# Local attention in five chunks of 448 and 384 queries, with borders in the middle of key tiles

**Trace summary.** The page is one execution under the profiler, slowest core; times in us unless marked ns, Lnnn a source line. Parts: engine busy times, 40 slices in busy tenths (PEclk is TensorE's granted clock), DMA queues, the critical chain, the costliest instruction groups (busy, mean ns, idle before and its releaser), DMA issues.

```text
span 593.2 us, 7817 instructions; the slowest of 8 cores (592.5 to 593.2 us)
## 1 busy us (share of the span) xinstructions
PE 583.0 (98%) x3012; PEld 283.2 (48%) x3012; DVE 163.3 (28%) x272; ACT 138.7 (23%) x239; POOL 70.3 (12%) x111
## 2 busy tenths in 40 slices
PE   6899999999999999999999999999999999999998
PEld 5754474544444444444444444444444444444444
DVE  5678044443003021211212030303121221203033
ACT  2565550100330302122120303030212112130300
POOL 8034000796200000000000000000000000000000
PEclk9999999999999999999999999999999999999999
DMA  8995768740592002804500072090000000212034
GB/s 174 253 319 108 93 122 101 117 69 0 73 174 38 0 2 27 101 15 53 90 1 0 1 97 46 2 141 1 2 0 1 0 1 1 90 54 106 36 124 161
DMA packets 26420, 41.42 MB, mean 70 GB/s; under 512 B 9616, under 2 KB 9872, under 8 KB 26384
## 3 DMA queue, kind: packets, MB, share of 16 engines
q0 software_dynamic: 12752, 29.36, 29.1%
q1 hardware_dynamic: 13632, 11.56, 6.6%
HBM read 51.40 MB, written 8.39 MB: 101 GB/s over the span
## 4 chain that ended last, share of the span: by engine, by line
PE 96%; DMA 3%; POOL 1%; issue 0%; DVE 0%; DVEq 0%; POOLq 0%
PE pb L350 37%; PE pb L331 37%; PE pb L312 9%; PE pb L274 9%; DMA win_sb<-wint 3%; PE pb L294 2%; PE pb L258 0%; POOL acc L174 0%; POOL win_sb L177 0%; DVE acc L476 0%; POOL i L183 0%; DVEq L475 0%; POOLq L77 0%
## 5 line engine op out<-in xcount | busy, mean ns | idle before, releaser
L350 PE MATMUL pb<-w2p,hid 128*128 128x512 bf16 (+1 forms) x1032 | 223.5, 377 | 0.0
L331 PE MATMUL pb<-xn,w1p 128*128 128x512 bf16 x1024 | 223.5, 379 | 0.0
L476 DVE TENSOR_TENSOR acc<-pb,acc 128x512 f32<-128x512 f32 x129 | 88.6, 687 | 353.1 <-PE pb L350 353.1
L564 ACT ACTIVATE hid<-pb,small_sb 128x512 bf16<-128x512 f32 x128 | 88.0, 687 | 368.6 <-PE pb L331 368.6
L350 PEld LDWEIGHTS pb<-w2p,hid 128*128 128x128 bf16 x1032 | 101.1, 98 | 120.1
L331 PEld LDWEIGHTS pb<-xn,w1p 128*128 128x128 bf16 x1024 | 100.0, 98 | 121.0
L274 PE MATMUL pb<-win_sb,xn 128*128 128x512 bf16 (+1 forms) x336 | 60.8, 338 | 1.9 <-ACT xn L492 0.9
L312 PE MATMUL pb<-wout_sb,att 128*128 128x512 bf16 x256 | 55.6, 379 | 0.0
L274 PEld LDWEIGHTS pb<-win_sb,xn 128*128 128x128 bf16 x336 | 32.2, 98 | 27.4 <-issue 2.7
L312 PEld LDWEIGHTS pb<-wout_sb,att 128*128 128x128 bf16 x256 | 25.0, 98 | 29.8
L241 POOL TENSOR_TENSOR acc<-acc,b_sb 128x1024 f32<-128x1024 f32 x16 | 37.2, 2348 | 6.1 <-DVE acc L445 6.1
(11 more groups left out here) (40 smaller groups left out, 88.7 us busy)
## 6 DMA issues: line engine op xcount, KB each, us to landing
w1p<-w POOLq DMA_DIRECT2D x4, 2048.0 KB, 25.7
w2p<-w POOLq DMA_DIRECT2D x4, 2048.0 KB, 19.5
out<-acc SPq DMA_DIRECT2D x31, 256.0 KB, 2.0
acc<-xp POOLq DMA_DIRECT2D x15, 512.0 KB, 24.4
win_sb<-wint POOLq DMA_DIRECT2D x4, 512.0 KB, 15.4
wout_sb<-woutt POOLq DMA_DIRECT2D x1, 2048.0 KB, 17.2
acc<-xp SPq DMA_DIRECT2D x1, 512.0 KB, 4.1
xh<-xp POOLq DMA_DIRECT2D x1, 512.0 KB, 31.9
```

Of the source, the lines that this page charges most:

```text
L331: mm = pe.matmul(pb[4 + g1 % 4][:, :], w1p[p % 2][:, col:col + 128], xn[:, dc * TOK + c * 512:dc * TOK + (c + 1) * 512], start=(dc == 0), ...
L350: mm = pe.matmul(pb[g2 % 4][:, 0:n], hid[i % 2][:, b * 512 + tt * 128:b * 512 + (tt + 1) * 128], w2p[p % 2][:, b * 1024 + col:b * 1024 + c ...
L476: v.tensor_tensor(dst, pb[g2 % 4][:, 0:n], dst, op=ALU.add).then_inc(s_fin, 1)
L564: sc.activation(hid[i % 2][:, b * 512:(b + 1) * 512], pb[4 + g1 % 4][:, :], AF.Relu, bias=small_sb[:, blk:blk + 1]).then_inc(s_relu, 1)
```

**Old kernel.**

- time, median of 3 runs (lowest to highest): 664.65 us (595.45 to 671.32)
- profiled execution: time: 594.79 us
- profiled execution: span, slowest core: 593.2 us (eight cores: 592.5 to 593.2)
- granted TensorE clock, all cores: 1.0
- busy: PE / PEld / DVE / ACT / POOL: 583.0 / 283.2 / 163.3 / 138.7 / 70.3 us
- chain that ended last: PE 96%, DMA 3%, POOL 1%

**Computes.**

```python
xn = layernorm(x)                                  # x: (4, 4096, 1024)
# attention: fixed Gaussian weights, no softmax, 8 heads of 128
std = [1, 2, 4, 8, 1, 2, 4, 8]; off = [-1, -2, -4, -8, -1, -2, -4, -8]
probs[h, q, k] = exp(-0.5 * ((k - q - off[h]) / std[h])**2) / (std[h] * sqrt(2 * pi))
v = xn @ input_weights.T                           # split in heads
attn = concat_heads(probs @ v) @ output_weight.T
ffn = relu(xn @ w1 + b1) @ w2 + b2                 # 1024 -> 4096 -> 1024
out = x + attn + ffn
```

**Modification.** The 2048 queries are cut at 448, 832, 1216 and 1600 (3.5, 6.5, 9.5 and 12.5 key tiles) instead of at 512, 1024 and 1536. A new function lists the key tiles that reach into a chunk for a given head width. The counts of the waits follow, four chunks stand before the first projection, and the last after it.

```diff
+QB = [0, 448, 832, 1216, 1600, OWN]
+NQ = len(QB) - 1
+
+def key_tiles(c, k):
+    got = []
+    for t in range(NT):
+        left = 128 * t - REACH[k]
+        lo, hi = max(QB[c], left), min(QB[c + 1], left + PCOL[k])
+        if lo < hi:
+            got.append((t, lo, hi))
+    return got
+
+def chunks_to(q):
+    return next(c + 1 for c in range(NQ) if QB[c + 1] >= q)
...
-            g.wait_ge(s_amm, 24)
+            g.wait_ge(s_amm, 8 * (NQ - 1))
             load_w1(0)
-            g.wait_ge(s_amm, 32)
+            g.wait_ge(s_amm, 8 * NQ)
             load_w2(0)
...
             def attend(c):
-                pe.wait_ge(s_vev, groups_of(4 * c + 4))
+                pe.wait_ge(s_vev, groups_of(key_tiles(c, 3)[-1][0]))
...
-                    tiles = [t for t in range(4 * c - 1, 4 * c + 5) if t >= 0]
-                    for t in tiles:
+                    tiles = key_tiles(c, k)
+                    for n, (t, lo, hi) in enumerate(tiles):
                         left = 128 * t - r
-                        lo, hi = max(512 * c, left), min(512 * c + 512, left + PCOL[k])
                         mm = pe.matmul(
-                            pb[4 + a % 4][:, lo - 512 * c:hi - 512 * c],
+                            pb[4 + a % 4][:, lo - QB[c]:hi - QB[c]],
                             vt[:, t * 1024 + h * 128:t * 1024 + (h + 1) * 128],
                             prob[:, POFF[k] + lo - left:POFF[k] + hi - left],
-                            start=(t == tiles[0]), stop=(t == tiles[-1]), skip_group_check=True)
+                            start=(n == 0), stop=(n == len(tiles) - 1), skip_group_check=True)
                     mm.then_inc(s_amm, 1)
             def project(c):
-                pe.wait_ge(s_ata, 4 * (c + 1))
-                pe.wait_ge(s_atd, 4 * (c + 1))
+                pe.wait_ge(s_ata, 4 * chunks_to(512 * (c + 1)))
+                pe.wait_ge(s_atd, 4 * chunks_to(512 * (c + 1)))
...
-            attend(0)
-            attend(1)
-            attend(2)
+            for c in range(NQ - 1):
+                attend(c)
             project(0)
-            attend(3)
+            attend(NQ - 1)
             project(1)
...
             def att_odd(c):
                 for a in range(8 * c + 1, 8 * c + 8, 2):
                     v.wait_ge(s_amm, a + 1)
-                    col = (a % 8) * OWN + c * 512
-                    v.tensor_copy(att[:, col:col + 512], pb[4 + a % 4][:, :]).then_inc(s_atd, 1)
+                    col, n = (a % 8) * OWN + QB[c], QB[c + 1] - QB[c]
+                    v.tensor_copy(att[:, col:col + n], pb[4 + a % 4][:, 0:n]).then_inc(s_atd, 1)
```

More of the change, by code:

```diff
@@ L322, in widen @@
                     if g1 == 0:
-                        pe.wait_ge(s_ata, 16)
-                        pe.wait_ge(s_atd, 16)
+                        pe.wait_ge(s_ata, 4 * NQ)
+                        pe.wait_ge(s_atd, 4 * NQ)
                     if g1 >= 4:
@@ L461, in _ @@
                 normalise(t)
-            att_odd(0)
-            att_odd(1)
-            att_odd(2)
+            for c in range(NQ - 1):
+                att_odd(c)
             residual(0)
-            att_odd(3)
+            att_odd(NQ - 1)
             residual(1)
@@ L514, in att_even @@
                     sc.wait_ge(s_amm, a + 1)
-                    col = (a % 8) * OWN + c * 512
-                    sc.copy(att[:, col:col + 512], pb[4 + a % 4][:, :]).then_inc(s_ata, 1)
+                    col, n = (a % 8) * OWN + QB[c], QB[c + 1] - QB[c]
+                    sc.copy(att[:, col:col + n], pb[4 + a % 4][:, 0:n]).then_inc(s_ata, 1)
             sc.wait_ge(s_one, 1)
@@ L556, in _ @@
                     kernel_row(t - 10)
-            for c in range(4):
+            for c in range(NQ):
                 att_even(c)
```

**Estimate beforehand.** TensorE was taken to bound the kernel in attention. About 0.8 us back from short matmuls, against 0.3 us of PSUM waits, gave net about -0.5 us from 594.79: 594.3 us, range 592.5 to 596.5.

**Outcome.** Run time stayed within half a per cent, up by 0.14%.

| | before | after |
|---|---|---|
| median time, 22 runs each | 595.28 us | 596.24 us |
| ratio, 95% interval | | 1.0014 (1.0008 to 1.0021) |
| profiled execution: span of the slowest core | 593.2 us | 594.7 us |
| attention on TensorE, core 1 | 13.78 us | 14.83 us |

The kernel became slower by a small amount that is clear of the noise: 0.0014 x 595.28 = 0.83 us (0.48 to 1.25). Runs in which part of the cores had a lower granted clock, two of the three known ahead of the prediction among them, are left out of the ratio.

A forecast was written before the change was run, and what follows sets the result against it.

The forecast's parts named there:

- The number of matmuls: Attention on TensorE: 184 matmuls and 30,768 columns over the eight heads, before and after; only their mix changes.
- the first w1 load: Weight transfer: starts some 0.7 us later, lands in 25.7 us, well inside the 41 us of projection after attention.
- Waits for a free buffer: Attention: VectorE's two copies, 1.1 to 1.2 us, come close to TensorE's 1.24 per four heads; PSUM waits cost 0.3 us.
- The 596 us given for a slower end: Strongest way to a slower end: mostly fixed copy time makes VectorE the bound of attention, giving 596 us.
- The gain, estimated at 0.8 us: Attention on TensorE: of at most 1.1 us lost to matmuls too short, about 0.8 us comes back.
- The rivals: Attention, other causes tested after the result: rate of VectorE's copies, matmuls of mid-tile pieces, the borders themselves; no chances given.
- no idle time: TensorE is busy for the whole window in the attention of the first three chunks and of the fourth.
- every piece but sixteen at 80 columns or more: Attention matmuls after the change: the smallest are 16 pieces of 60 columns, the rest have 80 or more.
- the busy 14.1 us: Attention on TensorE before the change: the time it takes by the profile, 14.1 us.
- the column rate's 13.0: Attention on TensorE: the 13.0 us it would take at the projection's rate of 0.424 ns a column.

**Why the prediction was wrong.**

The prediction said 594.3 us, half a microsecond less than before; measured were 596.24, inside the range of 592.5 to 596.5, but with the change 0.83 us slower (0.48 to 1.25). The main cause: the smaller chunks shorten the matmuls of four heads, but not in the same proportion the way of a PSUM buffer through matmul, copy and back, so TensorE waits for the widest head's buffer in each round of four heads. Attention grew from 13.78 to 14.83 us on TensorE. When the five-chunk kernel had eight buffers instead of four ahead of the first projection, it took 13.62 us, and the kernel was level with the one before (ratio 0.9999, 0.9990 to 1.0008).

- **What was right, and what was luck.** The number of matmuls stayed as it was (184). No transfer came to matter: the first w1 load was issued 1.49 us later on core 1, not 0.7, yet the projections behind attention kept their 41.44 us. Waits for a free buffer were named, with too small a price. The 596 us given for a slower end agrees with the measured time by luck: it was to come from VectorE as the bound of attention, and VectorE was idle in every round.
- **The step that failed: the waits, estimated at 0.3 us.** The estimate set two copies on VectorE (1.1 to 1.2 us; two of the measured 558 ns are 1.12) against the four heads' matmuls (1.24 us) and concluded that the engine only just keeps up. It keeps up easily: it is idle for 0.43 us in every round after the change. What binds is one buffer's latency, not an engine's rate. The widest head's buffer is copied in 0.56 us, TensorE's loads go on 0.12 us after the copy, and 0.78 us later its matmuls have run and the next copy starts: 1.46 us. Its matmuls are 1,128 columns, 0.48 us at the projection's 0.424 ns a column, so 0.56 + 0.48 us is work and the remaining 0.42 us, an estimate, is handing over; all of it must fit into the four heads' 1.27 us, as measured with eight buffers, and does not. The waits cost at least 14.83 - 13.62 = 1.21 us, four times the estimate.
- **Why chunks of 512 did not show it.** Copies of 512 columns take 691 ns, of 384 columns 558: a quarter fewer columns, a fifth less time. The handing over did not shrink with the chunk: in the first one, of 448 queries, the round that waits takes 1.55 us, of which 0.62 is the copy and 0.51 the widest head's 1,192 columns, which leaves the same 0.42. Copies of the same buffer followed each other every 1.75 us before and every 1.46 after, while without waits, with eight buffers, a round took 1.74 us with chunks of 512 and 1.27 with chunks of 384. Before, the loop just fitted: eight buffers in that kernel took attention from 13.78 to 13.74 us only.
- **The gain, estimated at 0.8 us, was also too large.** With eight buffers in both kernels, five chunks took 13.62 us and four chunks 13.74: 0.12 us for the new mix of matmuls, with a wait left in the first two groups of the five-chunk kernel. From the rounds without waits, 1.74 us for 3,904 columns and 1.27 for 2,928, it would be some 0.4 us over all of attention, an estimate. The prediction also had every piece but sixteen at 80 columns or more; the last chunk still ends in six pieces of 16, 30 and 62. It took the whole distance between the busy 14.1 us and the column rate's 13.0 for a loss to short matmuls. From start to start attention takes 13.78 us, since the modelled ends run on into the next stage, and of the 0.7 us that are left over the column rate most stays in the new cut as well.
- **The rivals.** Five chunks with borders at edges of key tiles (512 and 384 queries) kept the period (1.45 us) and the loss (attention 14.92 us, ratio 1.0020, 1.0010 to 1.0031), so the middle of the tile is not the cause. Swapping the copies, so that ScalarE with its 478 ns for 384 columns takes the widest heads, shortened the period to 1.36 us and attention to 14.17, so the copy is inside the loop that binds.
- **How it could have been read.** The forecast rested on "no idle time" of TensorE's matmuls before, which was right but did not say how near the loop was. The trace before gave a bound: of the period of 1.75 us, 0.69 is the copy and 0.64 the widest head's 1,504 columns, so at most 0.42 us is handing over. After the change the idle time of the matmuls is 0.2 us for all of attention, while more than 1 us is lost: the ends of matmuls are modelled and run over short gaps. The weight loads show it, with 0.22 us idle in each round, put down to "issue". A gap that comes back in every round is what the Trainium skill, "Perfetto Trace Analysis", section "Optimization Strategy", names as a possible sign of too few buffers; the trace agrees, since with more buffers the gap went and the round fell to 1.27 us. The Trainium skill, "Perfetto Trace Analysis", section "Matmul Optimizations", advises to use all eight PSUM banks; here that was worth 1.21 us of attention in five chunks and 0.04 in four. The loads show no shorter wait: with the copies swapped a round took 1.36 us, 0.09 more than without waits, and 73 loads stood in a row without a gap. The period of the rounds shows both.

Not settled is what the remaining distance from the column rate consists of (13.62 us against 13.05 for 30,768 columns at 0.424 ns).

**What to carry to other kernels.**

Where a few buffers take turns between two engines, compare two times: what the producer needs for one round of all buffers, and the longest way of a single buffer (its own production, the copy, and both handings over). Here, shrinking a chunk from 512 to 384 queries took the first from 1.74 to 1.27 us and the second only from at most 1.75 to 1.46, so a pipeline that just fitted started to wait, although the copying engine was idle for 0.43 of 1.46 us. More buffers, or the faster copying engine for the widest piece, were the remedies (1.21 and 0.66 us of attention). Such a wait is looked for in the period of the rounds against the time of their matmuls, then in the weight loads, and not in the idle time of the matmuls.

**What the runs showed of the hardware.**

A copy from PSUM to SBUF costs a fixed part beside its columns: on VectorE 691 ns for 512 columns and 558 for 384, that is 1.04 ns a column and about 160 ns (worked out from the two); on ScalarE 586 and 478, that is 0.84 ns a column and about 150 ns. The copies of 448 columns, with a mean of 623 and 535 ns, fit both. Between the end of the copy and the first weight load of the waiting head lay 0.12 us. The handing over in both directions together, an estimated 0.42 us, was almost as long as the 0.48 us of the widest head's matmuls in a chunk of 384 queries.
